# Grouped attention: where VectorE makes its part of the exponentials' low half among the maxima

**Profile.** One profiled execution on the slowest core, in us unless ns is written; L12 is line 12 of the kernel. 1 busy time (PEld: TensorE's weight loads), 2 busy tenths in 40 slices (PEclk: granted clock), 3 DMA queues, 4 the chain that ended last, 5 costly groups with the idle time before them and its releaser, 6 DMA issues. The chain is left out here.

```text
span 1374.7 us, 22523 instructions
## 1 busy us (share of the span) xinstructions
PE 1054.1 (77%) x7480; PEld 608.4 (44%) x7551; DVE 836.8 (61%) x1449; ACT 577.4 (42%) x876; POOL 503.2 (37%) x325
## 2 busy tenths in 40 slices
PE   3640599999368868868888576999998999999920
PEld 2320244444134444544545343555555565555600
DVE  3898799998676897978978576222222222222225
ACT  1665366666346656746647142111112333323300
POOL 1100210110415656737678642640003522366235
PEclk8875799999657899989989778999999999999965
DMA  8311000000220009700000121530005544687248
GB/s 302 130 54 68 0 1 0 0 0 0 77 46 1 1 1 371 273 1 1 1 1 1 30 99 54 195 122 0 0 0 189 194 139 141 208 265 245 96 125 259
DMA packets 67156, 126.84 MB, mean 92 GB/s; under 512 B 5728, under 2 KB 26464, under 8 KB 66592
## 3 DMA queue, kind: packets, MB, share of 16 engines
q1 hardware_dynamic: 48640, 86.16, 18.4%
q10 hardware_dynamic: 13344, 23.21, 5.1%
q0 software_dynamic: 5120, 16.78, 3.7%
HBM read 82.09 MB, written 44.04 MB: 92 GB/s over the span
## 5 line engine op out<-in xcount | busy, mean ns | idle before, releaser
L871 POOL TENSOR_TENSOR gqa_E_lo<-gqa_E 128x1024 bf16<-128x1024 f32 (+1 forms) x128 | 192.1, 1529 | 130.9 <-ACT gqa_E L1088 130.9
L1420 POOL TENSOR_TENSOR moe_place<-moe_place 128x3840 bf16<-128x3840 f32 x18 | 118.5, 6586 | 277.6 <-DMA moe_place<-in_w2T 271.7
L1771 DVE TENSOR_TENSOR moe_hT<-moe_psH,moe_hT 128x256 bf16<-128x256 f32 x72 | 30.6, 425 | 244.6 <-ACT moe_hT L1622 244.6
L1190 DVE TENSOR_REDUCE gqa_mx<-gqa_psM 128x1 f32<-128x512 f32 x256 | 163.0, 683 | 25.1 <-PE gqa_psM L922 23.1
L1520 PE MATMUL moe_psY<-moe_place,moe_hT 128*128 (+3 forms) x611 | 151.5, 390 | 13.3 <-issue 6.0
L922 PE MATMUL gqa_psM<-gqa_KT,gqa_QT 96*128 96x512 bf16 (+1 forms) x256 | 110.6, 439 | 41.6 <-DVE gqa_mx L1190 38.9
L1088 ACT ACTIVATE gqa_E<-gqa_psS 128x1024 f32<-128x1024 f32 x128 | 124.9, 1025 | 17.2 <-PE gqa_psS L944 15.8
L1617 ACT ACTIVATE moe_sg<-moe_psA 128x352 f32<-128x352 f32 x72 | 33.4, 464 | 213.4 <-PE moe_psA L1501 213.4
L514 PE MATMUL ffn_psG<-first_wgv,ffn_hqT 128*128 128x512 bf16 x496 | 115.8, 384 | 2.6 <-ACT ffn_hqT L569 1.8
L1520 PEld LDWEIGHTS moe_psY<-moe_place,moe_hT 128*128 128x128 bf16 (+1 forms) x648 | 63.5, 98 | 82.1 <-issue 16.3
L1203 DVE TENSOR_TENSOR gqa_E_lo<-gqa_E 128x640 bf16<-128x640 f32 x64 | 80.8, 1262 | 17.1 <-ACT gqa_E L1088 16.7
(11 more groups left out here) (240 smaller groups left out, 1995.2 us busy)
## 6 DMA issues: line engine op xcount, KB each, us to landing
tokens_sorted<-gqa_zeros SPq DMA_DIRECT2D x12, 1024.0 KB, 13.4
moe_place<-in_w1T SPq DMA_DIRECT2D x16, 704.0 KB, 4.8
moe_place<-in_w3T SPq DMA_DIRECT2D x16, 704.0 KB, 6.9
moe_xin<-tokens_sorted ACTq DMA_DIRECT2D x40, 256.0 KB, 2.7
experts_out<-moe_y ACTq DMA_DIRECT2D x40, 256.0 KB, 3.6
first_raw<-in_w_gvT SPq DMA_DIRECT2D x4, 2048.0 KB, 14.4
experts_out<-gqa_zeros SPq DMA_DIRECT2D x8, 1024.0 KB, 13.3
moe_place<-in_w2T SPq DMA_DIRECT2D x16, 512.0 KB, 8.1
```

What stands on the lines that cost most here:

```text
L871: pool.tensor_tensor(E_lo[h][:, c0:c1], E[h][:, c0:c1], E_hi[h][:, c0:c1], ALU.subtract).then_inc(s_elp, 1)
L1190: dve.tensor_reduce(mx[:, h, i:i + 1], psM[i % 2][:], AX.X, ALU.max, negate=True).then_inc(s_mx, 1)
L1420: pool.tensor_tensor(wlo[:, slot, 0:main], w[:, slot, 0:main], whi[:, slot, 0:main], ALU.subtract).then_inc(s_lo, 1)
```

**Old kernel.**

| what | value |
|---|---|
| median of 3 runs | 1367.41 us (1367.14 to 1375.04) |
| profiled execution | 1376.52 us, span 1374.7 us |
| busy: TensorE, VectorE, ScalarE, GpSimd | 77%, 61%, 42%, 37% |
| third batch of grouped attention: VectorE from its first low half to the end of its last maxima | 621.05 to 685.43 us, 16 heads |
| 640 to 660 us: TensorE, VectorE, GpSimd busy; granted clock | 16.06, 18.30, 13.83 us; 0.91 |
| 660 to 680 us: the same | 17.39, 19.84, 14.09 us; 1.00 |

**Reference program.**

```python
def _L1_xattn_ref(q, k, v, Wc, bc):
    qh = q.reshape(b, s, N_GROUPS, HEADS_PER_GROUP, HEAD_DIM).transpose(0, 2, 3, 1, 4)
    kh = k.reshape(b, s, N_GROUPS, HEAD_DIM).transpose(0, 2, 1, 3)
    vh = v.reshape(b, s, N_GROUPS, HEAD_DIM).transpose(0, 2, 1, 3)
    scores = jnp.einsum('bghsd,bgtd->bghst', qh, kh) * scale
    probs = jax.nn.softmax(scores, axis=-1)
    out = jnp.einsum('bghst,bgtd->bghsd', probs, vh)
    out = out.transpose(0, 3, 1, 2, 4).reshape(b, s, D_MODEL)
    return out @ Wc.T + bc
```

**Patch.**

`maxima` takes the tiles that it is to read. In each head VectorE now reads maxima 0 and 1, then makes its part of the next head's low half, then reads maxima 2 and 3. In the last two groups of the last batch there are no maxima, and nothing changes. The other engines' programs are as they were.

```diff
-            def maxima(b, g, h, first=False):
-                if h == 0 and not first:
+            def maxima(b, g, h, tiles=range(TB), first=False):
+                if h == 0 and tiles[0] == 0 and not first:
                     dve.wait_ge(s_nm, GROUPS * b + g)
-                for i in range(TB):
+                for i in tiles:
                     n = TB * (HEADS * b + HPG * g + h) + i
                     dve.wait_ge(s_mx_ps, n + 1)
                     dve.tensor_reduce(mx[:, h, i:i + 1], psM[i % 2][:], AX.X, ALU.max, negate=True).then_inc(s_mx, 1)
...
             def work_group(b, g, nb, ng, last):
                 for h in range(HPG):
+                    if nb < B:
+                        maxima(nb, ng, h, range(0, 2))
                     if not last or h + 1 < HPG:
                         lower_exps(b, g, h + 1)
                     if nb < B:
-                        maxima(nb, ng, h)
+                        maxima(nb, ng, h, range(2, TB))
                 if nb < B:
                     negative_maxima(nb, ng)
```

**Estimate beforehand.** The prediction took VectorE and GpSimd taking turns, together 3.5 us per head undisturbed, to limit the gain. +6 us in smooth stretches and -11 us in disturbed groups made a net -5 us: 1362 us, range 1347 to 1377.

**Effect.** The kernel now needs 1.4% more time.

The kernel with the change takes 1390.24 us (median of 4 runs, 1388.66 to 1390.95), the kernel before beside it 1369.8 us (1367.14 to 1375.04). The ratio is 1.0143, with a 95% interval of 1.0107 to 1.0179: 20.4 us slower, outside the predicted range. In two later series of 13 runs each the kernel before had medians of 1371.42 and 1371.86 us, against which the loss is 18.8 and 18.4 us.

A forecast was written before the change was run, and what follows sets the result against it.

The forecast's parts named there:

- the two engines take turns: At SBUF, VectorE's 640-column subtraction and GpSimd's alternate for whole instructions; VectorE's piece costs its own time plus GpSimd's rest.
- The gain: In disturbed groups, VectorE reads two maxima while waiting for GpSimd, TensorE stalls less: period 4.5 to about 4.1 us, -11 us.
- The loss in the smooth stretches: There VectorE asks in the middle of GpSimd's 1024-column instruction: period 3.6 to some 3.8 us per head, +6 us.
- The way to the slower side: Each VectorE request falls into GpSimd's long instruction: 0.4 us lost per head, +22 us, 1389 us; slower side's chance 0.13.

**Why the prediction was wrong.**

The main cause of the 20.4 us: VectorE's 640-column subtraction and GpSimd's subtractions exclude each other for whole instructions, and behind the second maximum VectorE asks more often in the middle of GpSimd's 1.89 us piece (46 of 64 times, 30 before). VectorE has hardly any slack there (before the change it was busy for 27.45 of 28.19 us in the last two groups of the third batch), so its waits become the kernel's time. With VectorE's subtraction replaced by a reduce that takes no turn (and that leaves this part of the low half out), the two orders lay 6.2 us apart; with GpSimd's 1024 columns cut in two, and all work kept, they lay 7.4 us apart (1362.6 and 1370.01 us). The loss is 20.4 us, or 18.4 us against a later median of the kernel before, so some 11 to 14 us of it hang on these turns and their length; 6 to 7 us stay open.

- **That the two engines take turns was right.** The prediction read it from one row of 2.51 us. With a reduce over the same columns in place of the subtraction no instruction took more than 0.822 us, beside GpSimd's untouched 1.89 and 0.83 us. The Trainium skill ("SBUF — State Buffer", section "SBUF: two separate sides") states it as an exclusive lock on the port pair that VectorE and GpSimd share, which a VectorE instruction with two SBUF inputs needs against a GpSimd instruction that reads SBUF, and which is held for the whole instruction. The traces agree: the subtraction has two such inputs and reached 2.39 us, the reduce has one and stayed at 0.81 us, and 44 of 45 subtractions that had to wait ended 0.68 or 0.69 us after the GpSimd instruction that they had met.
- **The gain was the term that missed most.** The prediction let VectorE read two maxima during its wait for GpSimd, so that TensorE's stall on a freed maximum bank shrinks, and priced that at 0.4 us per head for half of the 56 heads with maxima, -11 us. In the traces those stalls did not shrink, they rose from 38.9 to 41.5 us in total. In the first two groups of batches 2 and 3, 0.29 us per head was there (36.28 to 33.95 us in the third, where TensorE's longest such stall fell from 2.4 to 1.2 us and the granted clock rose from 0.91 to 1.00). But in batches 1 and 4 the same groups became 2.6 and 1.1 us longer, and all four together gained 0.9 us.
- **The loss in the smooth stretches was priced too low.** The prediction said itself that the request would fall into the middle of the long piece, but put only 0.2 us per head on it, +6 us in all: a period of 3.6 us was to become 3.8 us. In the last two groups of the third batch it went from 3.5 to 4.1 us, 0.55 us per head, and the last two groups of batches 1 to 3 together lost 9.0 us. Of the 4.40 us in the third batch 2.06 us is the 640-column subtraction and 1.63 us a subtraction of 16 columns behind each group's maxima, which waits for GpSimd too and had no term in the sum.
- **The sum.** Forecast were +6 and -11 us, a net of -5 us; the traces show +9.0 and -0.9 us, a net of +8.1 us in the four stretches of maxima (233.1 to 241.2 us).
- **What lies outside those stretches was left out of the sum.** From the first exponentials to the start of the expert layer the traces differ by 11.0 us (360.8 and 371.8 us), 8.1 us of it in the maxima and 2.9 us in the parts around them, and by 3.4 us after that, in code that nobody changed. The remaining 6 us up to 20.4 us is the profiled execution of before being above its median. Those 3.4 us are not explained; in the pair with the reduce this last part differed by +5.0 us and in the pair with 512-column pieces by -1.3 us, so it is no steady effect of the order.
- **The way to the slower side was named and underrated, and its number was partly luck.** The prediction gave 1389 us for the case that each request falls into GpSimd's long instruction and VectorE loses 0.4 us per head, 22 us in all, with a chance of 0.13 for that side; the kernel took 1390.24 us. The mechanism was this one, but the stretches of maxima grew by 8.1 us in the traces, 0.14 us per head, and the rest came from outside them or is not traced. The busy times of before spoke for this side: VectorE was busy for 19.84 of 20 us from 660 to 680 us, so anything added to it there had to appear nearly in full.
- **A tempting other reading does not hold.** ScalarE's wait for scores doubled with the change (15.8 to 33.6 us), which looks like TensorE's order holding the scores back. With both halves of the scores formed ahead of the maxima, that wait was back at 15.6 us, and the changed kernel still took 1391.21 us. That edit also forms each first maximum later; but with TensorE's order left alone and VectorE's turns taken away, the orders lay only 6.2 us apart.

What stays open: 6 to 7 us of difference between the orders remained both without turns of VectorE's large piece (6.2 us) and with the shorter pieces (7.4 us). In the pair with the reduce, VectorE's idle time ahead of the maxima is 32.2 us in the changed order against 17.1 us, so the order also leaves it waiting for TensorE more often; in the pair with the shorter pieces the two 16-column instructions took 19.0 us in the changed order against 12.5 us. Neither was separated further. Single traces bound this only loosely: from the first exponentials to the expert layer the orders differ by 11.0 us as they are, by 3.9 us with the reduce and by 9.1 us with the shorter pieces, while the unchanged part behind took anything from 585.4 to 591.4 us in the eight traces. The sizes above rest on the medians of whole executions.

**What to carry to other kernels.**

Before moving an instruction of VectorE that reads two SBUF operands, look where in GpSimd's instructions it will start, and price it at the rest of the one that it meets, its small instructions included; here what was added to the engine that was busy for 27.45 of 28.19 us showed in full, and a gain seen in two batches was gone in the sum over four. The length of one GpSimd instruction is a knob of its own: cutting 1.89 us into two of 1.03 us took 9 us off the kernel before and 20 us off the changed one, for 0.17 us more of GpSimd's time per head. And a wait that grows beside a loss is not yet its cause: undo it and see whether the time comes back, and look what else the edit moves.

**What the runs showed of the hardware.**

- Two small instructions behind the maxima, on 16 columns, wait for GpSimd as well, a cast with one SBUF operand (176 to 1797 ns after the change) and a subtraction with two (178 to 1809 ns). The subtraction, and one of its waits, which ends at 680.94 us, right behind GpSimd's 1.89 us piece that ends at 680.90 us:

```profile
L1198 DVE TENSOR_TENSOR gqa_nm<-gqa_mx,gqa_nm x16: 178/180/1809, 400.5 to 754.3; 128x16 bf16<-128x16 f32 x16
...
679.01 2.71 POOL L871 TENSOR_TENSOR gqa_E_lo<-gqa_E 128x1024 bf16<-128x1024 f32 x2 [0.64 <-ACT gqa_E L1088]
679.13 1.81 DVE L1198 TENSOR_TENSOR gqa_nm<-gqa_mx,gqa_nm 128x16 bf16<-128x16 f32 x1
```

- A VectorE reduce of 640 f32 columns from SBUF (0.81 us) and one of 512 from PSUM (mean 0.684 us after the change) run beside a GpSimd subtraction at full speed; a subtraction of two SBUF operands with the same 640 columns, 0.81 us at the least, does not (up to 2.52 us before the change).
- Cutting GpSimd's instruction in two costs little: 1.03 us for 512 columns at the least, against 1.89 us for 1024.
